# A convolution-attention-mixer kernel: four input buffers, gates by an absolute value, one cast for three FFN blocks, a folded norm, and an MLP that works on pairs of chunks

## The diff under test

Stage 1 has four input buffers where there were two; the loads of x start before those of the weights, and two pairs' statistics are taken before the weights are prepared, six more while GpSimd takes the powers. In stage 2 the zeroing is split between GpSimd and VectorE, and the twiddle tables are loaded there. In stage 3 the second batch norm is folded into the weights `w1`, once, and the chunks go to TensorE as they were loaded. The third block of 64 hidden channels of the MLP is computed for two chunks at once, in four products of 64 rows and 64 columns of weights, where it was one product of 128 x 128 for each chunk; its way down is made in the same manner. The real gate, relu(a - b) + relu(a + b), becomes max(a + |b|, 2a, 0). The FFN casts its three blocks of a chunk in one instruction.

```diff
 
-XR = 5
+XR = 6
...
-            xb = sb("x_stats_in", [128, 2, N], at=part)
+            xb = sb("x_stats_in", [128, 4, N], at=part)
...
             def _(sp):
+                def load(i):
+                    for b in range(2):
+                        sp.dma_start(xb[64 * b:64 * b + C, i % 4, :], x_pair[i, b]).then_inc(s_x[i % 4], 16)
+
+                for i in range(4):
+                    sp.wait_ge(s_pads[i], 1)
+                    load(i)
+                    if i == 1:
+                        sp.dma_start(wsb[:, :], wpack[:, 0:W_N]).then_inc(s_w, 16)
+                        sp.dma_start(psb[:, :], wpack[:, W_N:W_N + P_N]).then_inc(s_w, 16)
+                        sp.dma_start(csb[:, :], cpack).then_inc(s_w, 16)
...
-                sp.dma_start(wsb[:, :], wpack[:, 0:W_N]).then_inc(s_w, 16)
-                sp.dma_start(psb[:, :], wpack[:, W_N:W_N + P_N]).then_inc(s_w, 16)
-                sp.dma_start(csb[:, :], cpack).then_inc(s_w, 16)
-                sp.wait_ge(s_pads, 1)
-                with sp.Fori(0, PAIRS // 2) as j:
-                    for e in range(2):
-
-                        sp.wait_ge(xstat.sem, xstat.done(2 * j + e - 2))
-                        for b in range(2):
-                            sp.dma_start(xb[64 * b:64 * b + C, e, :], x_pair[2 * j + e, b]).then_inc(s_x[e], 16)
+                for i in range(4, PAIRS):
+                    sp.wait_ge(xstat.sem, xstat.done(i - 4))
+                    load(i)
...
-                nc.gpsimd.memset(xb[:, :, :], 0.0).then_inc(s_pads, 1)
+                for e in range(1, 4):
+                    nc.gpsimd.memset(xb[:, e, :], 0.0).then_inc(s_pads[e], 1)
...
+                def stats(i):
+                    dve.wait_ge(s_x[i % 4], 32 * (i // 4 + 1))
+                    for k in range(NCH):
+                        ins = nc.vector.bn_stats(st[:, i, k, :], xb[:, i % 4, k * CH:(k + 1) * CH])
+                    ins.then_inc(xstat.sem, 1)
+
+                nc.vector.memset(xb[:, 0, :], 0.0).then_inc(s_pads[0], 1)
+                stats(0)
+                stats(1)
...
-
+                link(nc.vector.tensor_scalar(rd2[:, :], w("rd"), 2.0, None, ALU.mult))
+                link(nc.vector.tensor_scalar(rb2[:, :], w("rb"), 2.0, None, ALU.mult))
+
+                for i in range(2, 8):
+                    stats(i)
...
             @block.gpsimd
             def _(pool):
 
-                for buf in (raw, res, v, p):
+                nc.gpsimd.memset(res.ap(), 0.0).then_inc(s_res0, 1)
+                for buf in (v, xm):
                     nc.gpsimd.memset(buf.ap(), 0.0).then_inc(s_init2, 1)
-                nc.gpsimd.memset(xm.ap(), 0.0).then_inc(s_init2, 1)
...
                 act.preload_act_table_set("natural_log_exp_and_others")
-                act.wait_ge(s_init2, 5)
+                act.dma_start(f2[:, :, :].rearrange("p k j -> p (k j)"), twiddles[:, 0:TW_F2]).then_inc(s_tw, 16)
+                act.dma_start(i2[:, :, :].rearrange("p k j -> p (k j)"), twiddles[:, TW_F2:TW_F2 + TW_I2])\
+                    .then_inc(s_tw, 16)
+                act.wait_ge(s_init2, 3)
                 evac_q(0, 0)
...
+                nc.vector.memset(raw.ap(), 0.0).then_inc(s_raw0, 1)
+                nc.vector.memset(p.ap(), 0.0).then_inc(s_init2, 1)
...
-            xn = sb("mlp_in", [128, 2, CH], at=part)
-            hid = sb("mlp_hidden", [128, 2, HB, CH], at=part)
+            fold = sb("bn2_fold", [128, 128], at=part)
+            s_fold = sem("mlp_weights_folded")
+            hid = sb("mlp_hidden", [128, HR, CH], at=part)
...
-            y16 = sb("ffn_y16", [128, HB, CH], f16, at=part)
+            y16 = sb("ffn_y16", [128, 2, HB, CH], f16, at=part)
...
+            def hidden_of(k):
+
+                if k == NCH - 1:
+                    return range(3 * k, 3 * k + 3)
+                return range(3 * k, 3 * k + 2) if k % 2 == 0 else range(3 * k - 1, 3 * k + 3)
+
+            def downs(n):
+
+                if n == NCH + 1:
+                    return [NCH - 1]
+                return [n - 3, n - 2] if n % 2 and n > 2 else []
+
+            def hid_slot(f, u):
+                return (HB * NCH * f + u) % HR
...
-                sp.dma_start(f2[:, :, :].rearrange("p k j -> p (k j)"), twiddles[:, 0:TW_F2]).then_inc(s_tw, 16)
-                sp.dma_start(i2[:, :, :].rearrange("p k j -> p (k j)"), twiddles[:, TW_F2:TW_F2 + TW_I2])\
-                    .then_inc(s_tw, 16)
...
-                def mlp_in(f, k):
-                    act.wait_ge(xm_in[k % XR], 32 * (XR_N[k % XR] * f + k // XR + 1))
-                    nc.scalar.activation(xn[:, k % 2, :], xmi[:, k % XR, :], ACT.Identity,
-                                         bias=bn_bias[1][:, :], scale=bn_scale[1][:, :]).then_inc(up_in.sem, 1)
-
                 def gelu(f, k):
-                    for j in range(HB):
-                        act.wait_ge(up_ps.sem, up_ps.done(f, HB * k + j))
-                        nc.scalar.activation(hid[:, k % 2, j, :], bank_of["up", HB * k + j][:, 0:CH], ACT.Gelu)\
+                    for u in hidden_of(k):
+                        act.wait_ge(up_ps.sem, up_ps.done(f, u))
+                        if HB * NCH * f + u >= HR:
+                            rnd, v = divmod(HB * NCH * f + u - HR, HB * NCH)
+                            act.wait_ge(dn_ps.sem, dn_ps.done(rnd, min(2 * (v // 6) + 1, NCH - 1)))
+                        nc.scalar.activation(hid[:, hid_slot(f, u), :], bank_of["up", u][:, 0:CH], ACT.Gelu)\
...
-                    for j, (sc, bi) in enumerate((("rd", "rb"), ("idg", "ib"))):
-                        nc.scalar.activation(tr[:, n % TR, j, 0:cnt * NJ].rearrange("p (k f) -> p k f", f=NJ),
-                                             xr[:, :, 0, :], ACT.Identity, bias=w(bi, slice(0, MH)),
-                                             scale=w(sc, slice(0, MH))).then_inc(pt_s.sem, 1)
+                    own = slice(0, MH)
+
+                    def tile(buf, j):
+                        return buf[:, n % TR, j, 0:cnt * NJ].rearrange("p (k f) -> p k f", f=NJ)
+
+                    nc.scalar.activation(tile(tr, 1), xr[:, :, 0, :], ACT.Identity, bias=w("ib", own),
+                                         scale=w("idg", own)).then_inc(pt_s.sem, 1)
+                    nc.scalar.activation(tile(tr, 0), xr[:, :, 0, :], ACT.Identity, bias=rb2[own, :],
+                                         scale=rd2[own, :]).then_inc(pt_s.sem, 1)
+                    nc.scalar.activation(tile(ur, 0), xr[:, :, 1, :], ACT.Abs, scale=w("idg", own))\
+                        .then_inc(pt_s.sem, 1)
 
                 def gate_relu(m, n):
                     cnt = X_T[n][1]
-                    for j in range(2):
-                        act.wait_ge(p2_s.sem, p2_s.done(m, 2 * n + j))
-                        buf = ur[:, n % TR, j, 0:cnt * NJ]
-                        nc.scalar.activation(buf, buf, ACT.Relu).then_inc(r2_s.sem, 1)
+                    act.wait_ge(p2_s.sem, p2_s.done(m, n))
+                    buf = ur[:, n % TR, 1, 0:cnt * NJ]
+                    nc.scalar.activation(buf, buf, ACT.Relu).then_inc(r2_s.sem, 1)
...
@@ -900,8 +938,8 @@
                     for j in range(HB):
                         n = HB * k + j
                         act.wait_ge(fu_ps.sem, fu_ps.done(t, n))
-                        act.wait_ge(hq_s.sem, hq_s.done(t, n - HB))
-                        nc.scalar.copy(y16[:, j, :], bank_of["fup", n][:, 0:CH]).then_inc(y16_s.sem, 1)
+                        act.wait_ge(hq_s.sem, hq_s.done(t, k - 2 if k else -1))
+                        nc.scalar.copy(y16[:, k % 2, j, :], bank_of["fup", n][:, 0:CH]).then_inc(y16_s.sem, 1)
...
-                        if f is not None and n in (3, 4):
-                            mlp_in(f, n - 3)
...
                             ffn_down(t, n - 1)
-                        if f is not None and 0 < n and n + 1 < NCH:
-                            mlp_in(f, n + 1)
...
-                    pe.wait_ge(up_in.sem, up_in.done(f, k))
-                    free("up", HB * k)
-                    free("up", HB * k + 1)
+                    pe.wait_ge(xm_in[k % XR], 32 * (XR_N[k % XR] * f + k // XR + 1))
+                    here = hidden_of(k)
+                    free("up", here[0])
+                    free("up", here[1])
                     for b in range(2):
                         own = slice(64 * b, 64 * b + 64)
-                        mm(bank_of["up", HB * k + b][:, 0:CH], w("w1", own)[:, 0:128], xn[own, k % 2, :])\
+                        mm(bank_of["up", here[b]][:, 0:CH], w("w1", own)[:, 0:128], xmi[own, k % XR, :])\
                             .then_inc(up_ps.sem, 1)
-                    free("up", HB * k + 2)
-                    mm(bank_of["up", HB * k + 2][:, 0:CH], w("w1")[:, 128:256], xn[:, k % 2, :])\
-                        .then_inc(up_ps.sem, 1)
-
-                def mlp_down(f, k):
-                    free("down", k)
-                    pe.wait_ge(gel.sem, gel.done(f, HB * k + HB - 1))
```

(163 more changed lines are left out.)

10 lines of the change are left out of this document (2 added, 8 removed).

## The computation

```python
def conv(x):                                  # L0
    qkv = conv1x1(bn(x))                      # batch statistics over all images
    x = x + conv1x1(window_attention(qkv))    # 4 heads, 64 windows of 49 tokens
    return x + conv1x1(gelu(conv1x1(bn(x), w1, b1)), w2, b2)      # 48 -> 192 -> 48
def mixer(t):                                 # L1, t = layernorm(tokens)
    X = fft(relu(bn(t @ w1.T)), axis=tokens)  # 48 -> 96, 3136 tokens
    xr = relu(X.real * rd - X.imag * idg + rb)
    xi = relu(X.imag * rd + X.real * idg + ib)
    return bn(real(ifft(xr + 1j * xi)) @ w2.T)
def ffn(t):                                   # inputs, weights, hidden rounded to fp8 e5m2, sums to f16
    return qlinear(relu(qlinear(t, W1, b1)), W2, b2)              # 48 -> 192 -> 48
x = conv(x); t = tokens(x)
t = t + mixer(layernorm(t)); t = t + ffn(layernorm(t))
```

## Baseline

| what | value |
|---|---|
| time, median of three runs (lowest, highest) | 3172.54 us (3171.48 to 3176.75) |
| profiled execution: its time, its span | 3180.14 us, 3178.5 us |
| TensorE busy (share of the span) | 2722.8 us (86%) |
| VectorE, ScalarE, GpSimd busy | 2050.2 us (65%), 2067.8 us (65%), 481.4 us (15%) |
| stage 1 ends, stage 2 starts | at about 168 us |
| last attention group; first product of stage 3 | at about 1088 us; between 1110 and 1120 us |
| TensorE, ScalarE busy in 1440 to 2000 us | 509.10 of 560 us, 385.27 of 560 us |
| ScalarE Relu of one gate tile part (L886), mean of one | 417 ns |
| VectorE gate_u, gate_t sums (L1208, L1212), mean of one, one after the other | 471 ns |
| VectorE cast to ffn_hidden (L1248) and its count in 1440 to 2900 us | 480 ns, 252 |
| ScalarE table load (L848, L946), mean of one, two a round | 1283 ns |
| DMA busy share, 40 to 50 us | 0.29 |
| landing of the two twiddle tables after their issue | 6.6 and 10.7 us |

### Its profile

How to read it: one execution, slowest core, us unless ns; L and a number is a source line. 1 busy time by engine, 2 the same in 40 slices (tenths; PEclk the granted TensorE clock), 3 DMA queues, 4 the chain that set the end, 5 groups by cost and what they waited for, 6 DMA issues and landing times.

```text
span 3178.5 us, 134827 instructions
## 1 busy us (share of the span) xinstructions
PE 2722.8 (86%) x56872; PEld 1894.4 (60%) x56872; DVE 2050.2 (65%) x3862; ACT 2067.8 (65%) x4353; POOL 481.4 (15%) x625
## 2 busy tenths in 40 slices
PE   0069999999999688999898999989998999999987
PEld 0057777777777555664664655646646556566464
DVE  2468888888888634646657557466475574674665
ACT  0057777777777556757658667577586585775764
POOL 3022222222222200001011011010010110100101
PEclk9999999999999899999999999999999999999997
DMA  6922222222222200001011010010010100100001
GB/s 114 148 47 66 65 63 66 65 63 66 65 63 66 88 17 17 13 22 32 4 31 29 5 32 16 19 32 12 23 32 2 33 21 13 32 15 20 21 6 28
DMA packets 146430, 124.87 MB, mean 39 GB/s; under 512 B 106064, under 2 KB 139856, under 8 KB 144336
## 3 DMA queue, kind: packets, MB, share of 16 engines
q1 hardware_dynamic: 137936, 101.19, 14.6%
q0 software_dynamic: 8192, 19.28, 1.8%
HBM read 81.86 MB, written 38.54 MB: 38 GB/s over the span
## 4 chain that ended last, share of the span: by engine, by line
PE 39%; ACT 11%; DVE 10%; issue 4%; DMA 0%; DVEq 0%; POOL 0%; POOLq 0%; ACTq 0%; SPq 0%
PE bank L987 39%; ACT gate_t L877 4%; ACT var_rstd L862 3%; DVE gate_t L1212 2%; DVE ffn_hidden L1248 2%; DVE gate_u L1208 2%; ACT gate_u L886 1%; DVE gated L1222 1%; DVE ffn_y L1244 1%; ACT squares L854 1%; ACT var_rstd L865 1%; ACT mlp_in L842 1%; DVE tokens_front L1237 1%; DVE mixer_tokens L1188 1%; ACT mixer_out L896 1%
## 5 line engine op out<-in xcount | busy, mean ns | idle before, releaser
L823 POOL TENSOR_TENSOR out_chunk<-tokens_tail,ffn_o 128x448 f32<-128x448 f32 x112 | 116.3, 1039 | 1845.3 <-DVE ffn_o L1253 1845.3
L631 DVE TENSOR_REDUCE max<-bank 113x16 f32<-113x784 f32 x256 | 248.0, 969 | 64.6 <-PE bank L545 64.6
L987 PE MATMUL bank<-mlp_in,weights 64*128 64x448 f32 (+1 forms) x672 | 227.4, 596 | 64.8 <-DVE tokens_front L1237 25.9
L634 DVE TENSOR_TENSOR shifted<-bank,max 113x784 f32<-113x784 f32 x256 | 249.8, 976 | 32.8
L987 PEld LDWEIGHTS bank<-forward_twiddles,dft 128*96 128x96 f32 x1600 | 198.2, 168 | 113.7 <-DVE gate_t L1212 62.4
L470 ACT ACTIVATE probsT<-bank 113x392 f32<-113x392 f32 x512 | 228.4, 507 | 53.5 <-PE bank L561 53.5
L987 PE MATMUL bank<-forward_twiddles,dft 128*96 128x128 f32 x1600 | 219.8, 281 | 31.3 <-DVE gate_t L1212 22.4
L877 ACT ACTIVATE gate_t<-bank,weights 96x256 f32<-96x256 f32 (+1 forms) x416 | 207.6, 552 | 49.9 <-PE bank L987 49.9
L1266 DVE SCALAR_TENSOR_TENSOR tokens_tail<-bank,bn_offset_col,tokens_tail 128x490 f32<-128x490 f32 (+1 forms) x112 | 76.4, 683 | 242.6 <-PE bank L987 242.6
L987 PE MATMUL bank<-wa,mixer_tokens 128*49 128x96 f32 x4096 | 191.9, 261 | 43.5 <-DVE mixer_tokens L1188 43.5
L545 PE MATMUL bank<-k,q 64*49 64x98 f32 x8192 | 202.7, 247 | 26.1 <-issue 25.4
(11 more groups left out here) (118 smaller groups left out, 5880.1 us busy)
## 6 DMA issues: line engine op xcount, KB each, us to landing
x_stats_in<-x_dram SPq DMA_DIRECT2D x32, 588.0 KB, 10.3
x_group<-x_dram SPq DMA_DIRECT2D x256, 73.5 KB, 2.6
x_residual<-x_dram SPq DMA_DIRECT2D x256, 73.5 KB, 1.9
x_mid<-x_mid_group POOLq DMA_DIRECT2D x256, 73.5 KB, 2.1
xmid_chunk<-x_mid SPq DMA_DIRECT2D x224, 84.0 KB, 2.1
out_dram<-out_chunk SPq DMA_DIRECT2D x224, 84.0 KB, 1.9
forward_twiddles<-twiddles_dram SPq DMA_DIRECT2D x1, 1600.0 KB, 6.6
inverse_twiddles<-twiddles_dram SPq DMA_DIRECT2D x1, 1568.0 KB, 10.7
```

The costliest lines, as they stand in the source:

```text
L631: nc.vector.tensor_reduce(top, src, AX.X, ALU.max).then_inc(mxs.sem, 1)
L634: nc.vector.tensor_tensor(p[PROW, b, :, :, :, 0:WT].rearrange("p r w s t -> p r (w s) t"), src, top.unsqueeze(3).to_broadcast([64 + WT, 2, ...
L823: nc.gpsimd.tensor_tensor(ob[:, k % 2, :], xb[:, tok], o16[:, k % 2, :], ALU.add)\
L987: return nc.tensor.matmul(dst, lhs, rhs, start=start, stop=stop)
```

## Timing with the edit

The edit saved 2.5% of the run time.

The changed kernel took 3093.57 us, the median of four runs (3089.09 to 3097.82), against 3174.22 us (3171.48 to 3176.75): a ratio of 0.9746, with a 95% interval of 0.9728 to 0.9764. That is 80.7 us less, where 104 us had been forecast. The two profiled executions lie 91.1 us apart (3178.5 and 3087.4 us of span), since the one of before (3180.1 us) is longer than all four of its timed runs and the one of after (3089.1 us) the lowest of its four; what follows compares those two.

A forecast was written before the change was run, and what follows sets the result against it. The prediction took the rounds to be bound by ScalarE early and TensorE later. Savings of 75 us (rounds), 24 us (stage 1 gap), 3 us (zeroing) and 2 us (twiddle tables) sum to 104 us, giving 3070 us, range 3032 to 3118 us.

The forecast's parts named there:

- 24 us forecast for the gap: Stage 1, DMA engines idle while weights are prepared: four buffers and the new order save 7 + 10 + 7 = 24 us.
- 3 us less forecast for the split zeroing: Start of the kernel: splitting the zeroing was to give about 3 us.
- the moved twiddle tables had been put at 2 us: Tables moved out of stage 3's way, nearly paid back by the fold and longer zeroing there: 2 us less.
- The four quarter products run side by side: MLP third block: four quarter products of a chunk pair take the time of one full product, saving 1.95 us a pair.
- the rival in which they run only two at a time: MLP third block: quarters run two at a time, TensorE saves nothing, time near 3125 us; chance one in six.
- The 5.9 us a round that TensorE was to save: MLP third block, up and down: three chunk pairs a round save 3 x 1.95 = 5.9 us of TensorE.
- ScalarE's 3.4 us a round: Rounds: ScalarE loses the 5.3 us norm pass, gains 1.9 us over 13 gate tiles (562 against 417 ns): 3.4 us less.
- ScalarE needs no further table for the absolute value: Gates; the opposite was the slower case: two table changes a gate tile, 534 us, about 3600 us; chance of slower 0.04.
- 4.7 us a round, 75 us over 16 rounds: Rounds: first parts go by ScalarE, the rest by TensorE, less some new waits from paired chunks: 4.7 us a round, 75 us.
- mostly third in line: VectorE in the rounds: one of four sums becomes lighter, two of three cast starts go; no saving in us given.

## Afterwards

### Why the prediction came out right, and where it was too high

The forecast was 3070 us (3032 to 3118); 3093.6 us was measured, 81 us less instead of 104. The direction and most of the causes held, one step of the sum did not.

**The main cause.** About 32 of the 81 us are the start, most of it stage 1: with four buffers and the loads of x ahead of the weights' the DMA engines read without a stop. With the changes of stages 1 and 2 alone the kernel took 3143.6 us against 3175.7. The other 49 us are the rounds, where TensorE, ScalarE and VectorE hand the work around. There the change pays because all three got lighter; a part of it alone pays little. At full clock the two parts of a round that the change touches, the tail's layer norm and the MLP part, took 70.1 us with the start alone changed. They took 70.1 us with the gates and the single cast added to it, 69.5 us with the quarter products and the folded norm added instead, and 66.8 us with all of it.

The half clock hides this in the total times. Half clock means that TensorE is granted 1.2 instead of 2.4 GHz for some microseconds. Four pieces were put back as they had been: the third hidden block chunk by chunk instead of in quarter products, a ScalarE pass over every chunk ahead of the MLP, the gates, and the three casts one by one. Put back one at a time they cost 12 us (quarters), 16 us (pass), 15 us (gates) and 11 us (casts) over the whole kernel; put back in twos, 46 us (quarters and pass) and 65 us (gates and casts). Of the single ones the 11 and 15 us are hardly clear of the scatter. At full clock the two parts of a round became longer by 1.94, 1.42, 1.22 and 1.09 us for the single pieces and by 3.34 and 2.66 us for the twos, so that within each two the pieces nearly add up. What does not add up is mostly the clock: its loss, the mean length of a round over that at full clock, was 1.85 us a round in the changed kernel, only 0.33, 1.86, 0.67 and 1.32 us with one piece back, and 1.36 and 2.68 us with two. With gates and casts as before, the quarters and the fold even made the kernel 15 us slower than the start alone (3158.2 against 3143.6 us), although their parts of a round are 0.6 us shorter at full clock: the clock's loss rose from 1.22 to 2.68 us.

**Stage 1: 24 us forecast for the gap, 22.8 to 33.9 us measured, 29 us on average.** These are ten traces with the new stage 1 against the one of before; the changed kernel's own trace gives 32.7 us. The gap from 20 to 50 us was read rightly. Not counted was that the first load of x goes out 2.3 us earlier (at 4.3 instead of 6.6 us), and that x is read at 157 to 179 GB/s from 60 to 110 us in the ten traces (168 in the changed kernel's own) where the kernel before had 154 GB/s. That this rate belongs to the change is not shown; it differs from trace to trace with the same code.

**The start of stage 2: 3 us less forecast for the split zeroing, 0.7 us more measured** (from the batch norm's first product to stage 2's, 15.3 us before and 16.0 us after). From there to stage 3's first product it took 4.0 us less, where the moved twiddle tables had been put at 2 us. The split zeroing lets the first load go out sooner, but the twiddle tables were put just ahead of it. Kernel before, timeline view (start us, us):
```profile
176.04 1.52 SPq L409 DMA_DIRECT2D x_group<-x_dram  x2
...
179.83 0.63 DVE L641 TENSOR_SCALAR xn_group<-x_group,bn_scale,bn_bias 128x392 f32<-128x392 f32 x1 [8.40 <-issue]
```
Kernel after:
```profile
136.50 0.39 ACTq L516 DMA_DIRECT2D forward_twiddles<-twiddles_dram  x1
...
136.93 0.45 ACTq L517 DMA_DIRECT2D inverse_twiddles<-twiddles_dram  x1
...
138.58 1.54 SPq L429 DMA_DIRECT2D x_group<-x_dram  x2
...
147.86 0.63 DVE L664 TENSOR_SCALAR xn_group<-x_group,bn_scale,bn_bias 128x392 f32<-128x392 f32 x1 [6.10 <-issue]
```
From the first load's issue to VectorE's first use it is 3.8 us before and 9.3 us after. The Trainium skill, "DMA: Bandwidth & Descriptors", section "Queues, rings and completion order", says that a DMA engine goes round between the queues that have work for it; this load beside 3.2 MB of tables on the other queue agrees. No run separates the tables from the rest of that delay.

**The four quarter products run side by side: right.** The four took 0.98 us in the timeline, where one full product had been priced at 1.02 us, so the rival in which they run only two at a time is out. The 5.9 us a round that TensorE was to save are 6.0 us by the sums of its groups (5.3 us of them the third block's), but 4.2 us of its busy time in an MLP part at full clock (41.13 before, 36.91 after).

**ScalarE's 3.4 us a round: somewhat too small.** Its busy time fell by 4.2 us a round; the pass with the absolute value took 484 ns and not the 562 ns of its neighbours.

**ScalarE needs no further table for the absolute value: right.** There are still two table loads a round, 24 in the twelve rounds of both kernels. The Trainium skill, "ScalarE: Activation LUTs", section "Table sets: the hidden batching unit", has abs in every set, and the trace agrees.

**The step that was too high: "4.7 us a round, 75 us over 16 rounds".** The forecast priced TensorE's 5.9 and ScalarE's 3.4 us, gave VectorE no price and took it for "mostly third in line". A mean round became 2.8 us shorter. The whole of stage 3 became 55 us shorter in the traces: 38 us in 14 rounds in the middle, nearly all the rest in the rounds at both ends that work on fewer pairs. The medians leave 49 us for the rounds. Two things were missed:
- The saving of one engine is not paid out where another one leads. At full clock the two parts of a round that the change touches became 3.27 us shorter. VectorE was third in the kernel before, where its savings alone were worth nothing (70.14 against 70.10 us), but not once the other two were lighter: with its old gates and casts put back into the changed kernel, the same two parts are 2.66 us longer at full clock (24.23 + 45.23 against 23.85 + 42.95 us), and TensorE's waits for VectorE's MLP output and gate sums rise from 32 to 81 us in 1460 us of rounds. Its busy time had fallen by 8.1 us a round, the most of the three. Leaving out ScalarE's Relu of the mirrored imaginary gate in the changed kernel, 13 passes a round, makes it 43 us faster still. The Trainium skill, "TensorEngine Tiling (Array Packing)", section "Performance Considerations", warns that tiling speeds up TensorE and not the reading of its results, which may come to limit. The trace agrees, with ScalarE busy for 5.00 of 5 us early in an MLP part and TensorE for 3.23; ScalarE was full there before the change too.
- The clock takes a part back. Half clock cost 1.85 us a round after the change and 1.36 us before; with the MLP chunk by chunk again it cost only 0.33 us. This is why the quarters, worth 1.95 us a round at full clock, were worth only 12 us over the whole kernel: a mean round differs by 0.4 us. The two stretches of half clock that were looked at in the changed kernel began right after TensorE had stood idle (busy for 1.33 of 3.5 us and for 0.29 of 3 us), but more idle time did not always mean more of it. TensorE stood idle for 11.9 us a round in the changed kernel, and with the gates put back for 13.6 us, where the clock cost only 0.67 us. Issuing one pair of products twice ahead of one of TensorE's waits kept the clock full in the MLP part (43.0 us in eleven of twelve rounds, 43.3 in one), but the half clock then fell in the transforms of 11 of 12 rounds, and the time did not fall (3099.5 us).

Not settled: how much of the 43 us of the Relu passes is ScalarE's work and how much the hand-over to VectorE that goes with it; and why the half clock falls in one part in one round and in another in the next, after waits of the same length. So it is not shown either that the lighter TensorE is the reason for the larger loss.

### What to carry to other kernels

When a round passes between engines that are each 60 to 90% busy, lighten all engines of the loop together: here two halves of the change were worth 0 and 0.6 us a round by themselves and 3.3 us together. Count a saving of TensorE only where the windows view shows TensorE full and the next engine with room. Price an edit by rounds at full clock and in combination, not by the total time of one put back alone: four pieces that cost 11 to 16 us each when put back cost 46 and 65 us in twos, mostly since the loss by the clock changed with each. The gap in which the DMA engines did nothing, at the start here, paid in full.

### What the runs showed of the hardware

- In the kernel after, each part of a steady round has the same length to 0.02 us in almost every round at full clock, and is longer by a nearly fixed step when the granted clock is halved in it: 1.65 us in the transforms, about 2.0 us in the MLP part. In the other kernels the step in the MLP part was 0.7 to 3.2 us. So a mean over rounds mixes lengths, and comparing rounds at full clock shows differences of 0.3 us that the total hides. The commonest length need not be the one at full clock: with the ScalarE pass back it was 44.16 us, and the one part with a clock of 1.00 took 43.45 us.
- A saving on TensorE can come with more half clock: with the MLP chunk by chunk the mean loss was 0.33 us a round, with the quarters 1.85 us. It does not follow TensorE's work alone, since the kernel before, with more of it, lost 1.36 us.
- Nearly the same code of stage 1 read x at 157 to 179 GB/s in ten executions (60 to 110 us), and ended between 131.4 and 142.4 us.
- One cast of 1344 columns took 968 ns of VectorE, three of 448 took 480 ns each and 121 us in all for 252, against 81 us for 84.
